# Two attention stages: a step deeper pipeline, paired tails, maxima on the loads' queue, four stack slots

**Profile.** One profiled execution on the slowest core, in us unless ns is written; L12 is line 12 of the kernel. 1 busy time (PEld: TensorE's weight loads), 2 busy tenths in 40 slices (PEclk: granted clock), 3 DMA queues, 4 the chain that ended last, 5 costly groups with the idle time before them and its releaser, 6 DMA issues. The chain is left out here.

```text
span 730.0 us, 20603 instructions
## 1 busy us (share of the span) xinstructions
PE 625.8 (86%) x7220; PEld 470.3 (64%) x7220; DVE 482.9 (66%) x1291; ACT 372.3 (51%) x755; POOL 287.5 (39%) x476
## 2 busy tenths in 40 slices
PE   7979999977769999999999996567878877777997
PEld 6546566655447777999999996434555655444553
DVE  6788898777552524666667774368779886645763
ACT  4446777665524333555555551326557666553443
POOL 5855554431230577750057301765553321211100
PEclk9989999989758999999999998859889999995999
DMA  5555444431017112341335313434342223000011
GB/s 188 160 146 140 120 132 116 117 106 30 18 31 259 36 53 94 101 125 57 88 87 141 87 44 107 123 98 107 103 128 75 71 76 90 26 3 1 30 44 44
DMA packets 75397, 65.76 MB, mean 90 GB/s; under 512 B 11281, under 2 KB 66466, under 8 KB 75298
## 3 DMA queue, kind: packets, MB, share of 16 engines
q1 hardware_dynamic: 58482, 50.27, 23.8%
q0 software_dynamic: 4096, 8.40, 4.0%
q10 hardware_dynamic: 12720, 5.77, 2.9%
HBM read 22.07 MB, written 16.65 MB: 53 GB/s over the span
## 5 line engine op out<-in xcount | busy, mean ns | idle before, releaser
L464 ACT ACTIVATE temp<-psum 128x1024 f32<-128x1024 f32 x128 | 131.0, 1023 | 108.3 <-PE psum L730 92.2
L595 DVE TENSOR_REDUCE a_negmax<-psum 128x8 f32<-128x1024 f32 x128 | 155.5, 1215 | 19.8 <-PE psum L718 18.6
L1367 PE MATMUL psum<-f_bxT,f_bw 128*128 128x128 f32 x624 | 82.4, 275 | 1.5 <-DVE f_bw L1218 1.5
L1381 PE MATMUL psum<-f_w,f_h 128*128 x624 | 82.3, 275 | 0.0
L942 POOL DMA_INDIRECT xs<-scratch,slots x64 | 61.8, 966 | 44.2 <-DVE slots L1157 25.3
L1367 PEld LDWEIGHTS psum<-f_bxT,f_bw 128*128 128x128 f32 x624 | 75.8, 192 | 1.7 <-ACT f_bxT L1029 1.7
L745 PE MATMUL psum<-temp,a_v_st 128*18 128x128 f32 x2048 | 75.9, 293 | 0.0
L1381 PEld LDWEIGHTS psum<-f_w,f_h 128*128 128x128 f32 x624 | 75.9, 192 | 0.0
L718 PE MATMUL psum<-k_stack,q_stack 62*128 62x128 bf16 x1024 | 53.4, 227 | 21.6 <-DVE a_negmax L595 21.0
L1227 DVE TENSOR_SCALAR f_h<-psum,f_bw 128x128 f32<-128x128 f32 x156 | 47.5, 346 | 23.5 <-PE psum L1367 22.8
L1029 ACT ACTIVATE f_bxT<-psum,f_nw 128x128 f32<-128x128 f32 x78 | 28.5, 367 | 65.1 <-PE psum L1353 65.1
(11 more groups left out here) (196 smaller groups left out, 1187.3 us busy)
## 6 DMA issues: line engine op xcount, KB each, us to landing
k_stack<-a_k_parts SPq DMA_DIRECT2D x96, 128.0 KB, 3.0
q_stack<-a_q_parts SPq DMA_DIRECT2D x96, 128.0 KB, 2.5
xs<-zeros ACTq DMA_DIRECT2D x8, 640.0 KB, 4.1
f_w<-in_f_w SPq DMA_DIRECT2D x18, 256.0 KB, 4.9
scratch<-xs SPq DMA_DIRECT2D x18, 256.0 KB, 3.1
ys<-f_y_out SPq DMA_DIRECT2D x18, 256.0 KB, 2.4
scratch<-in_ctx SPq DMA_DIRECT2D x16, 256.0 KB, 3.6
x<-in_x SPq DMA_DIRECT2D x8, 256.0 KB, 5.0
```

Of the source, the lines that this page charges most:

```text
L464: nc.scalar.activation(pt[:, b % 2, half].rearrange("p a b t -> p a (b t)"), ps[:, P2_BANK:P2_BANK + 2], ACT.Exp, scale=SCALE).then_inc(s[ ...
L595: nc.vector.tensor_reduce(negmax[:, b % 2, :, 4 * unit:4 * unit + 4], ps[:, bank:bank + 2].rearrange("p n (b t) -> p n b t", b=4), AX, ALU ...
L1367: last = nc.tensor.matmul(bank, bw[:, k % 2, bass.ts(hb, P)], bxT[:, k % 2], start=True, stop=True)
L1381: last = nc.tensor.matmul(bank, h[:, k % 2, 0, bass.ts(hb, P)], w2[:, e, bass.ts(hb, P)], start=hb == 0, stop=hb == HB - 1)
```

**Timings so far.**

| quantity | value |
|---|---|
| median of 3 runs | 732.58 us (731.57 to 733.46) |
| profiled execution: own time / span | 731.8 us / 730.0 us |
| busy over the span: PE, DVE, ACT, POOL | 625.8, 482.9, 372.3, 287.5 us |
| reductions of the maxima (L595) | 128, first at 34.5 us, last at 644.4 us |
| of them from 60 to 180 us (layer 0) | 49, so 24.5 items, 4.90 us an item |
| of them from 520 to 640 us (layer 1) | 48, so 24 items, 5.00 us an item |
| one reduction of 128x1024 | 1.21 us |

**Reference program.**

```python
x = x + attn(_layernorm(x), ctx, ctx, Wq, Wk, Wv, Wo)     # layer 0 with rope, layer 1 without
x = x + _L0_ffn_ref(_layernorm(x))                        # shared + 8 experts, top 2
x = x + attn(_layernorm(x), ctx, L1 weights)
x = x + _L1_ffn_ref(_layernorm(x))                        # 8 experts, top 1

def attn(query, key, value, Wq, Wk, Wv, Wo):              # 16 heads of 8 channels
    q, k, v = query @ Wq.T, key @ Wk.T, value @ Wv.T      # rope on q and k in layer 0
    attn = softmax(einsum('bhqd,bhkd->bhqk', q, k) / sqrt(8))
    return einsum('bhqk,bhkd->bhqd', attn, v) @ Wo.T
```

**Change tried.**

- The second product of an item moves from steps t-2 and t-3 to step t-3 for both halves, `pv` from t-3 to t-4; the order of the pieces in a step is new on every engine.
- The tail runs once for two items: two items' `u`, `y` and `yT` lie side by side, `transpose_u`, `normalise`, `transpose_y` and `copy_yT` come in step 6 after the pair's first item, `output` and `add_x` in step 7. The loop has two steps more at its end, one more at its start.
- `send_nm` moves from ScalarE's queue to SyncE's, which issues the stack DMAs; SyncE now walks the steps as the other engines do, with the stack DMAs of a step ahead of the maxima's.
- The stacks have four slots, not three. For room the FFN's `y_out` is put into `temp`.
- The product and copy of the values are made in two halves, two steps apart; the statistics are split into `bn_stats` and a later aggregation; in layer 1 the high and middle parts are made one step earlier and the adding of the routed rows one step ahead of the statistics.
- Wo is loaded by eight DMAs of its own, with its rows in the order of the new `y`.

```diff
@@ -34,7 +34,7 @@
...
-SLOTS = 3
+SLOTS = 4
@@ -228,13 +228,13 @@
...
-        C_AT, V_AT, K_AT, Q_AT, X_AT = (-4, -1, -2, 0, -2) if rope else (-4, -1, -2, 4, 2)
-        STAT_AT, NORM_AT = (-9, -4) if rope else (-6, -1)
-        HIGH_AT = 3 if rope else 1
-        MID_AT = 4 if rope else 2
+        C_AT, V_AT, K_AT, Q_AT, X_AT = (-4, -3, -2, 0, -2) if rope else (-4, -3, -2, 4, 2)
+        STAT_AT, NORM_AT = (-11, -5) if rope else (-7, -1)
+        HIGH_AT = 3 if rope else 0
+        MID_AT = 4 if rope else 1
         LATE = 22 if rope else 26
         GATHER = 20
-        FIRST = -17
+        FIRST = -18
@@ -253,10 +253,10 @@
...
-u = sb("u", [P, 2, P])
-rden = sb("rden", [P, BLK, 2])
-y = sb("y", [P, P])
-yT = sb("yT", [P, P])
+u = sb("u", [P, 2, 2, P])
+rden = sb("rden", [P, 2 * BLK, 2])
+y = sb("y", [P, 2, P])
+yT = sb("yT", [P, 2, P])
@@ -270,9 +270,8 @@
...
-sums = ps[:, TAIL_BANK, 0:2 * P].rearrange("p (m c) -> p m c", c=32)[:, :, 0:V_COLS].rearrange(
-    "p m (n d) -> p m n d", n=2)
-y_heads = y[:].rearrange("p (n m d) -> p m n d", n=2, m=BLK)
+sums = ps[:, TAIL_BANK].rearrange("p (m c) -> p m c", c=32)[:, :, 0:V_COLS].rearrange("p m (n d) -> p m n d", n=2)
+y_heads = y[:].rearrange("p i (m n d) -> p (i m) n d", m=BLK, n=2)
@@ -303,7 +307,8 @@
...
-        sp.dma_start(self.attn_w[:], self.ins[f"attn_w{l}"]).then_inc(s["w_in"], 16)
+        w_in = self.ins[f"attn_w{l}"]
+        sp.dma_start(self.attn_w[:, 0:5], w_in[:, 0:5]).then_inc(s["w_in"], 16)
...
+        for m in range(BLK):
+            sp.dma_start(w_o[2 * D * m:2 * D * (m + 1)], w_in[:, 5].rearrange("(n m d) c -> n m d c", n=2, m=BLK)[:, m],
+                         ).then_inc(s["wo_in"], 16)
@@ -327,12 +336,29 @@
...
-        for g in range(G):
-            if g + 2 < G:
+        def send_nm(b):
+            r = b % 2
+            sp.wait_ge(s["nm_out"], b + 1)
+            wait(sp, s["p2"], 2 * (b - SLOTS * GB) + 2)
+            for n in range(2):
+                rows = q_stack[SCORE_ROWS + n:P:TILE, b // GB % SLOTS].rearrange(
+                    "p (b j t) -> p b j t", b=BLK, j=GB)[:, :, b % GB]
+                sp.dma_start(rows, nmT[2 * BLK * n:2 * BLK * (n + 1), r]).then_inc(nm_sent[r], 16)
+        for t in range(FIRST, B + 2):
+            g = at(t, C_AT + 1)
+            if g is not None and g + 2 < G:
                 load_c(g + 2)
-            for w in (1, 0):
-                for part in range(3):
-                    stack(g, w, part)
+            for w, offset in ((1, K_AT), (0, Q_AT)):
+                g = at(t, offset + HIGH_AT)
+                if g is not None:
+                    stack(g, w, 0)
+                g = at(t, offset + MID_AT)
+                if g is not None:
+                    stack(g, w, 1)
+                    stack(g, w, 2)
+            if 0 <= t - 1 < B:
+                send_nm(t - 1)
         if l == 1:
             self.ffn1_store(sp)
 
...
-            nc.gpsimd.memset(q_stack[:, 2].bitcast(F32), 0.0).then_inc(cleared[2], 1)
-
-        for t in range(FIRST, B + 2):
+            for slot in range(2, SLOTS):
+                nc.gpsimd.memset(q_stack[:, slot].bitcast(F32), 0.0).then_inc(cleared[slot], 1)
+        for t in range(FIRST, B + 3):
             if 0 <= t - 1 < B:
                 split(t - 1)
-            if 0 <= t - 2 < B:
-                values(t - 2)
+            if 0 <= t - 3 < B:
+                values(t - 3)
             for w, offset in ((1, K_AT), (0, Q_AT)):
                 g = at(t, offset + 2)
                 if rope and g is not None:
@@ -440,9 +467,11 @@
...
-            act.wait_ge(s["v_mm"], g + 1)
-            nc.scalar.activation(v_all[:, bass.ts(g, GB)], four(ps[:, B_BANK]), ACT.Copy).then_inc(s["v_out"], 1)
+        def copy_v(g, half):
+            n = 2 * g + half
+            act.wait_ge(s["v_mm"], n + 1)
+            nc.scalar.activation(v_all[:, bass.ts(n, 2)], ps[:, B_BANK, 0:2 * P].rearrange("p (b t) -> p b t", b=2),
+                                 ACT.Copy).then_inc(s["v_out"], 1)
 
...
         def copy_u(b):
             act.wait_ge(s["pv"], 2 * b + 2)
-            wait(act, s["u_tr"], b)
-            nc.scalar.activation(u[:].rearrange("p a t -> p (a t)"), ps[:, PV_BANK, 0:2 * P], ACT.Copy,
+            wait(act, s["u_tr"], b // 2)
+            nc.scalar.activation(u[:, b % 2].rearrange("p a t -> p (a t)"), ps[:, PV_BANK, 0:2 * P], ACT.Copy,
                                  ).then_inc(s["u_out"], 1)
 
@@ -476,31 +505,24 @@
             wait(act, nm_sent[r], 32 * (b // 2))
             nc.scalar.activation(nmT[:, r], nm_psum[0:MAX_ROWS], ACT.Copy).then_inc(s["nm_out"], 1)
 
-        def send_nm(b):
-            r = b % 2
-            act.wait_ge(s["nm_out"], b + 1)
-            wait(act, s["p2"], 2 * (b - SLOTS * GB) + 2)
-            for n in range(2):
-                rows = q_stack[SCORE_ROWS + n:P:TILE, b // GB % SLOTS].rearrange(
-                    "p (b j t) -> p b j t", b=BLK, j=GB)[:, :, b % GB]
-                act.dma_start(rows, nmT[2 * BLK * n:2 * BLK * (n + 1), r]).then_inc(nm_sent[r], 16)
-
-        def copy_yT(b):
-            act.wait_ge(s["y_tr"], b + 1)
-            wait(act, s["o_mm"], b)
-            nc.scalar.activation(yT[:], ps[:, TAIL_BANK, 0:P], ACT.Copy).then_inc(s["yT"], 1)
+        def copy_yT(k):
+            act.wait_ge(s["y_tr"], k + 1)
+            wait(act, s["o_mm"], k)
+            nc.scalar.activation(yT[:].rearrange("p i t -> p (i t)"), ps[:, TAIL_BANK, 0:2 * P], ACT.Copy,
+                                 ).then_inc(s["yT"], 1)
 
         if l == 0:
             for slot in range(2):
                 nc.scalar.activation(q_stack[:, slot].bitcast(F32), zero_word, ACT.Copy,
                                      ).then_inc(cleared[slot], 1)
-            nc.scalar.activation(k_stack[:, 1].bitcast(F32), one_word, ACT.Copy).then_inc(cleared[1], 1)
-
-        for t in range(FIRST, B + 4):
+            for slot in (1, 3):
+                nc.scalar.activation(k_stack[:, slot].bitcast(F32), one_word, ACT.Copy).then_inc(cleared[slot], 1)
+        for t in range(FIRST, B + 6):
+            if 0 <= t - 5 < B:
+                copy_u(t - 5)
             if 0 <= t - 3 < B:
-                exp(t - 3, 1)
-            if 0 <= t - 1 < B:
-                copy_nm(t - 1)
+                exp(t - 3, 0)
             for w, offset in ((1, K_AT), (0, Q_AT)):
                 g = at(t, offset + HIGH_AT)
                 if g is not None:
@@ -508,18 +530,21 @@
                 g = at(t, offset + MID_AT)
                 if g is not None:
                     middle(w, g)
-            for piece, offset in ((copy_c, C_AT), (copy_v, V_AT), (copy_x, X_AT)):
-                g = at(t, offset + 1)
+            if 0 <= t - 1 < B:
+                copy_nm(t - 1)
+            if 0 <= t - 3 < B:
+                exp(t - 3, 1)
+            for piece, offset in ((copy_c, C_AT), (copy_x, X_AT)):
+                g = at(t, offset)
                 if g is not None:
                     piece(g)
-            if 0 <= t - 1 < B:
-                send_nm(t - 1)
-            if 0 <= t - 2 < B:
-                exp(t - 2, 0)
-            if 0 <= t - 3 < B:
-                copy_u(t - 3)
-            if 0 <= t - 4 < B:
-                copy_yT(t - 4)
+            for half in range(2):
+                g = at(t, V_AT + 2 * half)
+                if g is not None:
+                    copy_v(g, half)
+            k = pair(t, 6)
+            if k is not None:
+                copy_yT(k)
             n = NSLOT * GB // B
             if l == 0 and t >= 0 and t % GB == 1 and t < B:
                 rows = self.xs[:].rearrange("(c p) d -> p c d", p=P)
@@ -547,11 +572,11 @@
...
-                routed(b)
-                routed_second(b)
                 dve.wait_ge(s["routed"], b - HALF + 1)
             nc.vector.bn_stats(bn[:, g % 2, j], self.x[:, b]).then_inc(s["stats"], 1)
-            dve.wait_ge(s["stats"], b + 1)
+        def aggregate(g, j):
+            dve.wait_ge(s["stats"], GB * g + j + 1)
             wait(dve, s["rstd"], g - 1)
@@ -596,17 +621,21 @@
                                     ps[:, bank:bank + 2].rearrange("p n (b t) -> p n b t", b=4),
                                     AX, ALU.max, negate=True).then_inc(s["negmax"], 1)
 
-        def add_x(b):
-            dve.wait_ge(s["o_mm"], b + 1)
-            nc.vector.tensor_tensor(self.x[:, b], ps[:, TAIL_BANK, 2 * P:3 * P], self.x[:, b], ALU.add,
-                                    ).then_inc(s["x_add"], 1)
-
-        def normalise(b):
-            dve.wait_ge(s["u_tr"], b + 1)
+        def add_x(k):
+            dve.wait_ge(s["o_mm"], k + 1)
+            nc.vector.tensor_tensor(self.x[:, 2 * k:2 * k + 2],
+                                    ps[:, TAIL_BANK, 2 * P:4 * P].rearrange("p (i n) -> p i n", i=2),
+                                    self.x[:, 2 * k:2 * k + 2], ALU.add).then_inc(s["x_add"], 2)
+        def reciprocals(k):
+            dve.wait_ge(s["u_tr"], k + 1)
```

(189 more changed lines are left out.)

**Effect.** Change in run time: -7.6%.

The kernel after takes 676.82 us (median of 4 runs, 676.19 to 677.55) where the kernel before takes 732.58; run against run on one chip the ratio is 0.924 (0.922 to 0.926). The 711 us and the range of 692 to 733 us both missed: the gain is 56 us, 2.6 times the forecast of 21.6. The profiled execution took 677.55 us, its span is 675.8 us.

A forecast was written before the change was run, and what follows sets the result against it. No engine full; hand-over waits inside attention steps bound the kernel. Saving 32 x 0.85 = 27 us, giving back 4 us: 732.6 - 27 + 4 = 709.6, rounded up to 711 us for SyncE's new order; range 692 to 733 us.

The forecast's parts named there:

- That the steps were held up by waits inside them, not by a full engine: Attention stages: steps of 4.90 and 5.00 us hold 4.31 and 4.01 us of PE work; the rest is hand-over.
- three wait rows: Attention steps: PE before the output product 8.4 us, DVE before add_x 14.0 us, PE before the first product 11.4 us.
- The term for the output product, 0.35 us in every step: PE's attention step: output a step after its input removes the 8.4 us wait over 24 items, 0.35 us a step.
- The DMA issues of 0.51 us: ScalarE's queue in attention: it loses two DMA issues of 0.51 us an item, which the loads' queue gains.
- The rival, SyncE's queue holding up the maxima: SyncE in attention: maxima queue behind late stack DMAs, second product waits 0.2 us a step, about 748 us; slower: chance 0.14.
- the 4.1 us of the forecast: SyncE's queue in an attention step: stack DMAs 3.08 us plus the maxima's 1.02 us, under the step but not by much.
- Pairing, put at 0.2 us of VectorE: Attention tail on DVE: pairing halves the fixed cost of reciprocal, divide and add, some 0.2 us an item.
- The ends: +4 us forecast: Attention stages: two extra steps at each end and one at the start give back about 4 us.

**Why the prediction was wrong.**

**That the steps were held up by waits inside them, not by a full engine: right.** A step was 4.9 to 5.0 us with 4.3 and 4.0 us of PE work in the stretches read for the prediction, and over the whole of a layer 4.93 and 5.37 us became 4.11 and 4.44 us.

**The main cause of the 56 us is the order of PE's list.** Two pieces stood ahead of work that could have run: the transposition of the maxima, which waits for GpSimd, and the output product, which waits for ScalarE's copy. In the new kernel both come later. The transposition was what mattered in the first 22 steps of each layer. There the new kernel is 34.7 us faster than the old one, and putting the transposition back to its early place in the new kernel costs 32.0 of these. Over the whole kernel that edit took it from 676.8 to 718.5 us, 41 us, with 31 us of PE standing in front of the transposition. The output product was what mattered in the last nine steps of each layer. There the new kernel is 19.5 us faster, and moving only the output product and add_x in the old kernel gave 12.4 us; the whole of that kernel went from 733 to 707.3 us. The two are no shares of a sum (41 + 26 is more than 56): the 41 us also hold that more of the new step stands behind the transposition than stood behind it in the old one, and 8 us of the 26 lie outside the attention steps.

**The step that failed: the saving of a step was sized by three wait rows, 0.35 us in layer 0 and 0.5 us in layer 1; measured were 0.82 and 0.93 us.** The rows were PE's wait for the copy of yT (8.4 us over 24 items, 0.35 us), VectorE's before add_x and PE's for the reduction. PE's wait for GpSimd's split, in front of the transposition of the maxima, was in the profile too (3.3 us from 40 to 180 us, 8.3 us from 480 to 670 us) and had no term. It was small as a row and large as a cause: it stood near the head of each step with the rest of the step behind it. Its longest case, 2.85 us, stands in a step of 9.9 us, in which the clock also fell to half speed. The stretch of layer 1 that the prediction read, 520 to 640 us, begins behind that step and behind one of 7.7 us, and shows only 2.6 us of this wait. Making GpSimd's inverse_std a step later, in the old kernel with the output product moved, gave 7 to 9 us.

**The term for the output product, 0.35 us in every step, missed both ways.** With that product and add_x moved alone, the first 22 steps of a layer became 0.09 and 0.05 us shorter, and the last nine 0.86 and 0.52 us. Late in a layer the wait is a link of a ring through ScalarE: copy of yT, output product, second half of the second product, exponential, copy of the maxima, DMA issue, exponential, copies, 4.74 us around. ScalarE idled 0.91 us in every turn, behind the output product; with the product moved the same steps take 4.0 us. There the wait's row shows half of its cost, since the delay went on through ScalarE. In the steps with group work something else came last.

**The DMA issues of 0.51 us were named, but not priced.** "ScalarE loses two DMA issues" had no term either. In the new kernel, giving them back to ScalarE costs 10 us. In the old kernel taking them off gave 2 to 4 us, since the maxima then wait for the stack DMAs (5.8 us from 60 to 140 us) as the second product comes a step too early. The Trainium skill, "DMA: Bandwidth & Descriptors", section "Issuing engines are not separate DMA queues", says that initiating DMAs on several engines only saves the sequencer's issue time, which is usually small beside the DMA itself. Here the issue time was 1.07 us in a ring of 4.74 us, which is not small for the engine that issues.

**The rival, SyncE's queue holding up the maxima: it did not come.** It is a real mechanism, as the old kernel with the sends on SyncE showed (5.8 us of such waits from 60 to 140 us), but in the new one PE waits only 0.2 us for these DMAs in all of layer 0. Its second products come a step later, which is the likely reason; no run changed that alone. The DMAs took 3.0 us of SyncE's queue in a step, not the 4.1 us of the forecast.

**Pairing, put at 0.2 us of VectorE: the wrong engine.** VectorE's share is about right: three operations of 0.25 + 0.29 + 0.29 us an item became 0.35 + 0.42 + 0.42 us a pair, 0.24 us less an item. What counts is PE, now the fullest engine: from 60 to 140 us the transposes and the output product took 1.17 us an item, now 1.76 us a pair, 0.29 us less an item. With 0.66 us of PE work a pair added to the new kernel it took 11 us more, half of what was added; by that rate the pairing's own 0.29 us on 64 items is worth some 10 us, an estimate.

**The ends: +4 us forecast, measured +5.1 at the start, -5.4 between the layers' attention and +0.6 at the end**, about 0 in sum. That the extra steps cost nothing is partly luck of the clock: between the layers it averaged 0.93 before and 0.96 after, behind the last reduction 0.87 and 0.92. That is some 17 and 8 us less at half speed, worth at most 8 and 4 us (an estimate), in stretches that the change leaves nearly as they were.

**The clock as a rival for the whole.** The granted clock averaged 0.929 over the old kernel's span and 0.949 over the new one's, about 104 and 69 us at half speed. Half speed can cost at most half of its time (32 matmuls took 1.91 us at half speed and 1.07 us at full), so the 35 us less are worth at most 18 us of the 56, an estimate. In layer 0 the averages are about equal (0.96) and the saving is 25.6 us all the same, so the clock is not the main cause; in layer 1 it can hold at most 5 of the 28.9 us.

**What stays open.** The deeper step and the pairing were never undone by themselves. The four slots neither: with three, the new order would have SyncE wait, in layer 1, for second products whose maxima stand behind that wait in the same queue, so this was not timed. Of the 30 us between the old kernel with the output product moved (707 us) and the new kernel (677 us) the runs don't split what belongs to the transposition's place, the queue, GpSimd's order and the pairing.

**What to carry to other kernels.**

In a pipeline written as one list per engine, a wait costs what stands behind it in the list, not what its row says: follow the ring of engines round from one exponential (or whatever paces) to the next, add DMA issues as work of the engine that makes them, and compare the sum with the step. Do it for each kind of step: here the last nine steps of a layer and the first 22 were held up by different pieces. Pieces that depend on a late helper go late in the list; here one step more of depth made room for that. Price such a reordering also by the step time against the busy time of the fullest engine: that gap, 0.6 us in layer 0 and 1.0 us in layer 1 in the stretches read, came nearer to the measured 0.82 and 0.93 us than the rows of waits. It is no bound, since in layer 0 PE's own work fell as well.

**What the runs showed of the hardware.**

An engine's idle time "before" an instruction can be its own DMA issue: 1.07 of 1.20 us before ScalarE's exponential. With the DMAs of the maxima on the queue of the stack DMAs, the second product of the old kernel waited up to 1.6 us for one (5.8 us from 60 to 140 us), where with ScalarE's queue the trace has no such wait. The granted clock was 0.50 from 511 to 517 us, where a wait of PE of 2.85 us ended at 511.8 us, and 1.00 from 504 to 510 us; 32 matmuls of `pv` took 1.91 us at the lower clock and 1.07 us at the higher. PE runs its matmuls in the order of its list: putting one matmul of 0.23 us earlier in the step of the new kernel, where its input was late, changed the time by 41 us. The Trainium skill, "PSUM — Partial Sum Buffer", section "Engine vs sequencer instructions", says that matmuls start and complete in program order, while weight loads can overlap them. The trace agrees: 31 us of waits stand in front of that matmul.
